# Wide attention's sixteen groups written out in place of a loop over twelve of them

**Trace summary.** The page is one execution under the profiler, slowest core; times in us unless marked ns, Lnnn a source line. Parts: engine busy times, 40 slices in busy tenths (PEclk is TensorE's granted clock), DMA queues, the critical chain, the costliest instruction groups (busy, mean ns, idle before and its releaser), DMA issues. The chain is left out here.

```text
span 2017.7 us, 53101 instructions
## 1 busy us (share of the span) xinstructions
PE 1553.3 (77%) x17910; PEld 1026.8 (51%) x17941; DVE 1305.4 (65%) x3015; ACT 1190.5 (59%) x2307; POOL 856.9 (42%) x822
## 2 busy tenths in 40 slices
PE   4699894999949995796488878777866579974886
PEld 2366562444426663342266667666652246653654
DVE  4567665777748785666578667776854567757332
ACT  3376684555539995675466556555645369983342
POOL 3376682222238895233122222222221358875553
PEclk7899995999959995898699889999987789975999
DMA  5222110000023220100000000000000243311110
GB/s 161 70 75 67 45 33 2 4 0 0 0 79 104 83 61 1 42 0 4 0 2 2 2 2 2 3 2 2 2 2 6 103 108 86 94 56 47 43 51 18
DMA packets 73008, 74.05 MB, mean 37 GB/s; under 512 B 9984, under 2 KB 66278, under 8 KB 72560
## 3 DMA queue, kind: packets, MB, share of 16 engines
q1 hardware_dynamic: 69696, 65.06, 11.1%
q0 software_dynamic: 3120, 6.30, 1.1%
HBM read 40.79 MB, written 25.62 MB: 33 GB/s over the span
## 5 line engine op out<-in xcount | busy, mean ns | idle before, releaser
L1311 POOL TENSOR_TENSOR work<-work 128x512 f16<-128x512 f32 x384 | 435.1, 1158 | 150.9 <-ACT work L1149 138.0
L1223 DVE TENSOR_REDUCE work<-bank 128x4 f16<-128x512 f32 x384 | 257.9, 691 | 66.6 <-PE bank L1068 64.2
L1148 ACT ACTIVATE work<-bank 128x512 f16<-128x512 f32 x384 | 243.0, 633 | 85.3 <-PE bank L1080 79.1
L892 POOL TENSOR_TENSOR work<-work 128x512 f16<-128x512 f32 x96 | 112.2, 1169 | 410.2 <-ACT work L719 398.4
L1149 ACT ACTIVATE work<-bank 128x512 f32<-128x512 f32 x384 | 243.9, 635 | 0.0
L1631 PE MATMUL bank<-xnT,stacks 128*128 (+1 forms) x744 | 203.5, 385 | 7.2 <-DVE work L1710 3.7
L1698 POOL TENSOR_TENSOR work<-work 128x512 f16<-128x512 f32 x72 | 83.4, 1158 | 263.3 <-ACT work L1692 263.3
L1068 PE MATMUL bank<-stacks 128*128 128x512 f16 x384 | 150.4, 394 | 30.6 <-DMA stacks<-in_k_rows 21.0
L1684 ACT ACTIVATE work<-bank 128x512 f32<-128x512 f32 x160 | 95.4, 597 | 110.2 <-PE bank L1631 109.9
L1095 PE MATMUL bank<-stacks,work 128*128 128x9 f16 x1536 | 152.5, 168 | 8.3 <-POOL work L1311 6.5
L1080 PE MATMUL bank<-work,stacks 128*128 128x128 f16 x1536 | 151.4, 222 | 0.5
(11 more groups left out here) (284 smaller groups left out, 4036.8 us busy)
## 6 DMA issues: line engine op xcount, KB each, us to landing
heads<-work SPq DMA_DIRECT2D x144, 128.0 KB, 2.4
stacks<-heads SPq DMA_DIRECT2D x192, 96.0 KB
work<-ctxT SPq DMA_DIRECT2D x24, 256.0 KB, 3.7
X<-in_x SPq DMA_DIRECT2D x4, 512.0 KB, 6.5
stacks<-in_ctx SPq DMA_DIRECT2D x4, 512.0 KB, 6.3
W_ffn<-in_F_up SPq DMA_DIRECT2D x1, 2048.0 KB, 7.7
W_ffn<-in_F_down SPq DMA_DIRECT2D x1, 2048.0 KB, 11.9
rows<-X SPq DMA_DIRECT2D x1, 2048.0 KB, 9.3
```

The costliest lines, as they stand in the source:

```text
L892: pool.tensor_tensor(Plo[:, quad, :], P32[:, quad, :], Phi[:, quad, :], ALU.subtract).then_inc(s["plo_pool"], 1)
L1148: act.activation(Phi[:, quad, :], ps[:], ACT.Exp, scale=scale)
L1223: dve.tensor_reduce(dst, PS[quad % 2][:].rearrange("p (h k) -> p h k", h=4), AX, ALU.max).then_inc(s["max_done"], 1)
L1311: pool.tensor_tensor(Plo[:, quad, :], P32[:, quad, :], Phi[:, quad, :], ALU.subtract).then_inc(s["plo_pool"], 1)
```

**Old kernel.**

| what | value |
|---|---|
| median of three timed runs | 2016.73 us |
| profiled execution, its own time | 2019.65 us |
| profiled execution, span of the trace | 2017.7 us |
| TensorE matmuls busy | 1553.3 us (77%) |
| VectorE busy | 1305.4 us (65%) |
| ScalarE busy | 1190.5 us (59%) |
| GpSimd busy | 856.9 us (42%) |
| granted TensorE clock, mean over the span | 0.881 |
| wide attention's low halves on GpSimd (L892), first and last start | 1020.2 and 1494.4 us |

**Computes.**

```python
x = x + tanh(g_xattn[2]) * L2_xattn(layernorm(x), ctx_1024, ...)

def L2_xattn(x, context, ln_gamma, ln_beta, w_q, w_kv, w_out, b_out, gate):
    xn = layernorm(x, ln_gamma, ln_beta)
    q = (xn @ w_q).reshape(B, SQ, 16, 64)
    k, v = split(context @ w_kv)            # 16 heads of 64 each
    scores = einsum('bqhd,bkhd->bhqk', q * SCALE, k)
    attn = softmax(scores)
    out = einsum('bhqk,bkhd->bqhd', attn, v).reshape(B, SQ, 1024)
    return (out @ w_out + b_out) * tanh(gate[0])
```

**Change tried.** The helper that lays out the iterations no longer opens a loop: all 19 iterations are emitted one after the other by every engine, with constants for the group number. The iterations themselves are not touched, and neither is their order.

```diff
         def rounds(eng, iteration):
 
-            lead = 4
-            for g in range(lead):
-                iteration(g, g % 2)
-            if NG > lead:
-                with eng.Fori(lead // 2, NG // 2) as r:
-                    iteration(2 * r, 0)
-                    iteration(2 * r + 1, 1)
-            for g in range(NG, NG + 3):
+            for g in range(NG + 3):
                 iteration(g, g % 2)
```

**Estimate beforehand.** TensorE and VectorE together were taken to bound the wide attention stage. From 2016.73 us, 30.65 us for five long groups and at most 1.2 us more go, leaving about 1986 us, range 1980 to 1995 us (8 in 10).

**After the run.** Change in run time: -1.7%.

The written-out kernel takes 1982.03 us (median of four runs, 1981.02 to 1984.99); the kernel before, run beside it, takes 2016.62 us. That is 34.6 us less; the ratio is 0.9825 with a 95% interval of 0.9806 to 0.9844.

The account below looks back on a forecast made before the run.

Parts of the forecast that it names:

- every other looped group was longer by the jump: Wide attention loop: five long groups add up to 176.65 us, undisturbed ones would make 146.0 us, so 30.65 us go away.
- 11.1 us of TensorE standing with nothing to release it: First scores of a group in wide attention: TensorE stands five times without a visible releaser; the jump lies there.
- if the twelve groups also run at the written-out 29.10 us, another 1.2 us go, at most: Wide attention: extra gain of at most 1.2 us if all twelve groups match the group taken as already written out.
- The rival, that fresh code stalls in each group as a jump does: Wide attention: twelve stalls of about 6.1 us replace five, adding about 43 us, 2060 us in all; slower given 0.03.
- the group at 29.10 us with the clock at 1.00: Wide attention: group taken as already written out, cited as speaking against fresh code stalling each group.
- The fear of a lower clock in a stage without pauses: Wide attention: smaller risk that the stage without pauses draws a lower clock later; no size or separate chance given.

**Why the prediction was right, and where its sum fell short.**

The prediction was 1986 us, 1980 to 1995 us, faster; 1982.03 us was measured, inside the range. The gain was 34.6 us where about 31 were forecast.

**The main cause is TensorE's jump back to the head of the loop, five times about 6.1 us.** The prediction said that every other looped group was longer by the jump, 176.65 us for five instead of 146.0 us, and that these 30.65 us would go. The groups are cut at a subtraction on GpSimd that runs six times in each. With the loop left on TensorE alone, and the three other engines written out, the stage took 29.91 us more than all written out, with five groups of 34.5 to 35.0 us among groups of 28.63 us. With the loop left on the three others and TensorE written out, no group was long. With two jumps back instead of five there were two long groups. TensorE's branch at the loop's end took 3.5 to 3.7 us at each of the five jumps, and 0.08 us at the last pass, where it does not jump; on the other three engines it took at most 0.062 us.

**What a jump is made of.** TensorE stood twice at each jump in the kernel before, about 3 us in front of the first scores and 2.3 us in the midst of them, 5.3 us on the mean (26.5 us for five). An undisturbed group has 0.76 us of waiting at that place, so about 4.5 us of a jump are added standstill. The other 1.6 us or so are a balance: TensorE's busy time grew from 24.8 to between 26.3 and 27.8 us in a long group, 2.3 us on the mean, and its other waits shrank by 0.7 us. The busy time grew with the lower clock behind the jump: the granted clock of a long group was 0.86 to 0.95, the change between full speed (2.4 GHz) and its lower level (1.2 GHz) averaged over the group. The queue that carries TensorE's instructions moved 64 packets of 16 KB with five jumps, 59 with two and 54 with none. Each of the ten standstills has one such packet, and TensorE goes on 1.2 to 1.5 us after the packet's end. So after a jump code is brought in that straight code would have had already, two packets for two standstills. That TensorE stands because it waits for these packets is read from their counts and times; the trace names VectorE for the first standstill and nothing for the second, and what fills the 1.2 to 1.5 us behind a packet is not shown. The kernel's loop in another attention stage fits this: its pass is shorter (1386 matmuls and weight loads against 1698), no such packet moved in the passes behind its jumps, and TensorE's branch back took 0.21 to 0.24 us.

The Trainium skill, "Runtime: NRT & Kernel Launch", section "Instruction fetch mechanics", says that prefetch of instructions is purely sequential and that a taken branch out of the fetched window stalls until its target has been fetched. The traces agree where packets had to come, with 5.3 us of standing per jump on TensorE. The Trainium skill, "Advanced Engine Details and Errata", section "Control Flow Timing", gives about 108 ns for a compare-and-branch. The branches on TensorE in loops of one pass, which compare but do not jump back, measured less, 67 to 76 ns. Six of them on each engine cost 0.04 us over the stage, and the jump back on TensorE costs far more than that.

**The profile's releaser was misleading, and the prediction used half of the wait.** It spoke of 11.1 us of TensorE standing with nothing to release it. The other 15.4 us at the same place were put down to VectorE. They are the same cost: with VectorE written out and only TensorE looped, 15.2 us were still put down to VectorE. The sum did not suffer, as it was taken from the lengths of the groups.

**The step that failed: "if the twelve groups also run at the written-out 29.10 us, another 1.2 us go, at most".** The 29.10 us were not those of written-out code. GpSimd's first subtraction is the last step of iteration 1, so each group runs from the end of one iteration to the end of the next, and the group from 1072.35 to 1101.45 us is iteration 4, the first half of the first pass of the loop. Written out, a full group takes 28.70 us; an undisturbed looped one took 29.20 us. All twelve groups therefore gave 6.1 us (36.8 us over the stage less 30.65 us for the jumps), not at most 1.2. Of the 36.8 us only 34.5 us show in the span, as the profiled execution of the new kernel reached the stage 1.6 us later and took 0.7 us longer behind it; why was not tried. With ScalarE looped alone, groups took 29.08 to 29.18 us but for one of 29.36 us, and with TensorE looped alone the undisturbed ones took 28.63 us: the larger part of the 0.5 us is ScalarE's looped code. Its exponentials start later behind TensorE's turned scores (25.1 us of waiting over eleven groups, 18.1 us written out); what in that code delays them was not tried.

**The rival, that fresh code stalls in each group as a jump does,** was rightly given little, but its reason fails: the group at 29.10 us with the clock at 1.00, taken as written-out code, was looped code, so the kernel before had shown no full written-out group. That part was luck. The new kernel shows it: written out, the fourteen groups from 1046 to 1445 us ran at a clock of 1.00 with no such standstill, and with fewer instruction packets than the loop. The fear of a lower clock in a stage without pauses did not come true either.

**What to carry to other kernels.**

In a software pipeline with a loop, ask the profile for the loop's line first: the duration of TensorE's branch says whether the jump back costs. It took 3.5 to 3.7 us in this loop and 0.21 to 0.24 us in a shorter one of the same kernel, so a jump as such is not dear. That the length of the pass decides, and from what length on, was not tried. Then cut the windows group by group: a regular long group with a fallen clock at every pass is the jump, and its price is its length less that of its neighbour, times the number of jumps. Here writing out, or longer passes, took it away in proportion (five jumps 30 us, two about 12 us), and only TensorE's loop had to go for four fifths of the gain (29.9 of 36.8 us). Before calling a group "written out" or "looped", count iterations from the pipeline's first instruction, because the reference for the neighbour's length depends on it.

**What the runs showed that was not expected.**

- With TensorE written out and the other three engines looped, the jumps of ScalarE, VectorE and GpSimd cost nothing visible: 29.16 us for a group with the jump, 29.26 us for its neighbour. Their passes have 39 to 221 instructions; whether a longer one would cost was not tried.
- Jumps back on TensorE took 0.21 to 0.24 us in another, shorter loop of the same kernel, against 3.5 to 3.7 us here.
- TensorE's looped groups between jumps were not slower than written out (28.63 against 28.70 us), while ScalarE's loop cost 0.4 to 0.5 us in every group.
- A wait put down by the profile to VectorE for 15.4 us stayed (15.2 us) when VectorE's code was written out; it was TensorE's own standstill.
